# Lower half of the next queries ahead of the reciprocal of the row sums in each group's last slot

## The edit

In the last slot of each group but the eighth, VectorE's lower half of the next group's queries stands ahead of the reciprocal for the head before; the other slots keep their order. No instruction is added or dropped, and no semaphore wait changes its count.

```diff
             for i in slots():
                 g, r = divmod(i, GH)
+                if r == 3 and group_in(g + 1):
+                    query_low(g + 1)
                 if i >= 1:
                     normalise(i - 1)
                 finish_gates(i, (0,))
-                if r == 3 and group_in(g + 1):
-                    query_low(g + 1)
                 dve.wait_ge(s_done, i + 1)
                 v.reduce_max(neg_max[:, i % PROBS:i % PROBS + 1], s_bank[i % 2][:, :], AX_X,
                              negate=True).then_inc(max_ready, 1)
```

## The computation

```python
h = layernorm(x) * (1 + ca) + sa
q = rmsnorm(h @ w_qa) @ w_qb            # 32 heads: 128 plain + 64 rotary dims
kv = h @ w_kva                          # latent keys 64 + rotary 64
scores = q @ k.T * scaling              # per head, 512 keys
attn = softmax(scores)                  # exp(s - max) / row sum
out = (attn @ v) @ w_o
x = x + ga * out
x = x + gb * (layernorm(x) * (1 + cb) + sb) @ (ffn + lora)
```

## The kernel as it stood

| What | Value |
|---|---|
| time, median of 3 runs | 151.16 us |
| profiled execution, span of the slowest core | 149.1 us (cores 147.7 to 149.1) |
| busy: TensorE, VectorE, ScalarE, GpSimd | 91%, 81%, 67%, 60% |
| chain that ended last, shares | PE 38%, DVE 31%, ACT 11%, issue 8%, DMA 7% |
| GpSimd's multiply waited for the reciprocal | 18.9 us, 18 times |
| VectorE's lower query half waited for the upper half | 1.9 us, 3 of 9 times |
| chain of waits, pieces at 37.01 and 88.31 us | DVE q_lo L798, followed by DVE neg_max L904 |

### Profiler output for the unedited kernel

How to read it: one execution, slowest core, us unless ns; L and a number is a source line. 1 busy time by engine, 2 the same in 40 slices (tenths; PEclk the granted TensorE clock), 3 DMA queues, 4 the chain that set the end, 5 groups by cost and what they waited for, 6 DMA issues and landing times.

```text
span 149.1 us, 2615 instructions; the slowest of 8 cores (147.7 to 149.1 us)
## 1 busy us (share of the span) xinstructions
PE 135.2 (91%) x833; PEld 114.0 (76%) x833; DVE 121.4 (81%) x268; ACT 100.1 (67%) x230; POOL 89.8 (60%) x94
## 2 busy tenths in 40 slices
PE   0499988999988998999999999999999979999993
PEld 0298877888776676888788877888878858879993
DVE  0489757958999999999997998999999887777612
ACT  3425586977976598696867759786899587751300
POOL 1000079556856687666658756667798899993300
PEclk9999999999999999999999999999999999999999
DMA  4999997498999981474779207935993910000002
GB/s 107 205 288 322 332 339 243 149 228 274 275 313 323 320 296 41 97 253 43 232 202 338 112 8 144 347 134 169 257 348 101 353 49 0 0 2 0 0 4 70
DMA packets 10526, 27.28 MB, mean 183 GB/s; under 512 B 1552, under 2 KB 2320, under 8 KB 9360
## 3 DMA queue, kind: packets, MB, share of 16 engines
q1 hardware_dynamic: 10080, 26.32, 57.8%
q10 hardware_dynamic: 432, 0.79, 2.3%
HBM read 26.84 MB, written 0.26 MB: 182 GB/s over the span
## 4 chain that ended last, share of the span: by engine, by line
PE 38%; DVE 31%; ACT 11%; issue 8%; DMA 7%; SPq 4%; ACTq 0%; DVEq 0%
DMA wm_a<-in_w_mod_a 7%; DVE neg_max L904 6%; PE ps L551 5%; DVE mod_sum L717 4%; DVE pt_lo L883 3%; PE ps L537 3%; PE ps L581 3%; SPq L325 3%; PE ps L687 2%; PE ps L583 2%; PE ps L582 2%; ACT pt_hi L1121 2%; ACT probs L1141 2%; PE ps L521 2%; PE ps L565 2%
## 5 line engine op out<-in xcount | busy, mean ns | idle before, releaser
L1251 POOL TENSOR_TENSOR wo_lo<-wo_in,wo_hi 128x512 fp32r<-128x512 f32 x28 | 37.2, 1332 | 7.6 <-ACT wo_hi L1096 7.6
L1265 POOL TENSOR_TENSOR probs<-probs,row_rec 128x512 f32<-128x512 f32 x25 | 26.5, 1059 | 19.2 <-DVE row_rec L874 18.9
L1141 ACT ACTIVATE probs<-ps,neg_max 128x512 f32<-128x512 f32 x32 | 22.1, 690 | 12.5 <-DVE neg_max L904 12.5
L883 DVE TENSOR_TENSOR pt_lo<-ps,pt_hi 128x512 fp32r<-128x512 f32 x32 | 21.9, 684 | 2.5 <-ACT pt_hi L1121 2.2
L904 DVE TENSOR_REDUCE neg_max<-ps 128x1 f32<-128x512 f32 x32 | 21.6, 676 | 2.5 <-PE ps L527 2.5
L1121 ACT ACTIVATE pt_hi<-ps 128x512 fp32r<-128x512 f32 x32 | 19.2, 599 | 5.9 <-PE ps L537 5.6
L537 PEld LDWEIGHTS ps<-ident,probs 128*128 128x128 f32 x128 | 15.9, 140 | 4.3
L537 PE MATMUL ps<-ident,probs 128*128 128x128 f32 x128 | 19.1, 272 | 0.0
L1096 ACT ACTIVATE wo_hi<-wo_in 128x512 fp32r<-128x512 f32 x28 | 17.8, 634 | 0.2 <-DMA wo_in<-in_wo_pack 0.2
L581 PE MATMUL ps<-wo_hi,v_lo 128*128 128x512 f32 x28 | 12.3, 438 | 2.3 <-issue 1.3
L521 PE MATMUL ps<-kt_hi,q_hi 128*128 128x512 f32 x32 | 14.2, 445 | 0.1
(11 more groups left out here) (170 smaller groups left out, 323.5 us busy)
## 6 DMA issues: line engine op xcount, KB each, us to landing
wo_in<-in_wo_pack SPq DMA_DIRECT2D x7, 1024.0 KB, 8.1
wq_in<-in_wq_pack SPq DMA_DIRECT2D x8, 512.0 KB, 10.8
wm<-in_w_mod SPq DMA_DIRECT2D x16, 256.0 KB, 6.7
wm_a<-in_w_mod_a SPq DMA_DIRECT2D x8, 256.0 KB, 10.1
rope_in<-in_rope_pack SPq DMA_DIRECT2D x8, 256.0 KB, 9.9
wv_in<-in_wv_pack SPq DMA_DIRECT2D x8, 256.0 KB, 4.2
wo_last<-in_wo_pack SPq DMA_DIRECT2D x1, 1024.0 KB, 8.0
w_ffn_sb<-in_w_ffn SPq DMA_DIRECT2D x1, 1024.0 KB, 10.9
```

What stands on the lines that cost most here:

```text
L883: v.tensor_tensor(pt_lo[:, g % 2, :, h, :], t_bank[i % 2][:, :].rearrange("p (j q) -> p j q", q=P), pt_hi[:, g % 2, :, h, :].bitcast(fp32) ...
L1141: a.activation(probs[:, i % PROBS, :], s_bank[i % 2][:, :], ACT.Exp, bias=neg_max[:, i % PROBS:i % PROBS + 1], accum_out=row_sum[:, i % PR ...
L1251: gp.tensor_tensor(wo_lo[:, m % WO_RING, :], wo_in[:, m // GH % 2, m % GH, :], wo_hi[:, m % WO_RING, :].bitcast(fp32), ALU.subtract).then_ ...
L1265: gp.tensor_tensor(probs[:, n % PROBS, :], probs[:, n % PROBS, :], row_rec[:, n % PROBS:n % PROBS + 1].broadcast_to((P, S)), ALU.mult).the ...
```

## Timing with the edit

Slower: a run takes 2.2% more time than it did.

The changed kernel takes 154.53 us (median, 154.26 to 154.87) against 151.1 us measured beside it: 1.0225 times the time before, with a 95% interval of 1.02 to 1.0251. That is 3.4 us slower, where 151.2 us was forecast and 151.6 us was the upper end of the range.

A forecast was written before the change was run, and what follows sets the result against it. VectorE itself was taken as the limit in most changed slots, its row maximum releasing the exponential. Swap neutral, first group's wait +0.07 us, GpSimd's 0.6 us absorbed: sum +0.07 us, forecast 151.2 us, range 150.8 to 151.6 us.

The forecast's parts named there:

- every changed slot: Seven changed slots: the reciprocal, and GpSimd's multiply with it, comes about 0.6 us later in each, GpSimd being idle until then.
- the swap is neutral on VectorE: Most changed slots: reciprocal (0.07 us) and lower half (0.59 us) delay the row maximum equally in either order.
- the 0.07 us that were forecast: First group's wait for the upper half, at 37.01 us: the reciprocal, formerly in the gap, now delays the maximum 0.07 us.
- the three such waits that the prediction allowed for: VectorE waits for the upper half in at most three slots: at most about +0.2 us, only the first group's on the chain.
- the multiply's results come in time: GpSimd's multiply about 0.6 us late; that head's transposes three slots later, and the next slot's 1.21 us idle time absorbs it.
- nothing of it reaches TensorE: Conclusion on GpSimd's late multiply: idle time takes up the 0.6 us, so no delay reaches TensorE.
- The stated way to the other side: Late multiplies hold up output weights' lower halves or transposes, 0.6 us once: 151.8 us; slower by over 0.2% had chance 0.20.

## Afterwards

### Why the prediction was wrong

The forecast was 151.2 us (150.8 to 151.6) and no measurable difference; measured were 154.53 us.

- **The main cause.** Putting the lower half of the queries first makes the reciprocal, and with it GpSimd's multiply by it, about 0.6 us later in a group's last slot (not in the first and seventh groups', where GpSimd was at work on something else until then, so the prediction's "every changed slot" was five of seven). GpSimd's next instruction, the lower half of the output weights (1.3 us), then runs at the same time as VectorE's modulation sums and VectorE's own multiply of the probabilities. Where GpSimd's instruction comes first they stand still until it ends, and the profile shows them as longer, not as waiting. VectorE's seven multiplies grew from 4.7 to 7.7 us and the first modulation sums from 3.9 to 5.1 us. VectorE's busy time grew by 3.4 us in all and the span by 3.5 us, for VectorE sets the pace there: ScalarE's idle time ahead of its exponentials, which VectorE's row maximum releases, grew from 12.5 to 17.3 us.
- **What shows it.** With VectorE's order as before and only GpSimd's multiply held back until the lower half of the queries was written, the kernel took 154.01 us. With the change in full, but GpSimd's lower half of the output weights ahead of its late multiply in four slots, it took 151.35 us, level with the 151.2 us of the kernel before beside it. With that lower half cut to 16 columns in two heads of each of the first seven groups, the order of before took 149.57 us and the changed order 149.23 us.
- **Right: the swap is neutral on VectorE.** Reciprocal and lower half delay the maximum equally in either order. In the fifth group's last slot (the slot at 88.16 us before, named as the sixth group's ahead of the prediction) the two took 0.67 us after and 0.66 us before. In the first group, where VectorE waits for the upper half, the change cost the 0.07 us that were forecast. Of the three such waits that the prediction allowed for, two lie ahead of the changed slots, at the first group's own queries; a new one of 0.18 us came up in the seventh group's last slot, for another 0.07 us.
- **Right, and misleading: the multiply's results come in time.** GpSimd's multiply is some 0.6 us late, and the idle time of the next slot, 1.21 us before, takes this up: 0.61 us are left. The transposes follow two slots behind the multiply, not three, which is time enough: with the multiply later still (in the third group 0.67 us behind the maximum, against 0.16 us after the change) the time was 151.35 us, so the late probabilities show no cost.
- **The step that failed** is the conclusion from it, that the idle time takes up GpSimd's 0.6 us and "nothing of it reaches TensorE": the cost of GpSimd's delay was put at nothing, and the kernel lost 3.4 us. It asked only who waits for GpSimd's results. It did not ask beside which instructions of VectorE GpSimd's would now run. The trace of before held the price: the same VectorE multiply took 0.49 us in five slots and 1.47 us at 115.25 us, where a lower half of GpSimd had started at 115.14 us (the rows stand below).
- **The stated way to the other side**, transposes or output weights held up once for 0.6 us (151.8 us), named the right instructions but the wrong path. The loss comes several times, and one collision brings on the next: in the third group the sums lost 0.6 us, VectorE's multiply came late by that, and so lost another 0.94 us.

VectorE's long multiply before, and GpSimd's instruction beside it:

```profile
115.25 1.47 DVE L877 TENSOR_SCALAR probs<-probs,row_rec 128x512 f32<-128x512 f32 x1
```
```profile
115.14 1.29 POOL L1251 TENSOR_TENSOR wo_lo<-wo_in,wo_hi 128x512 fp32r<-128x512 f32 x1 [0.55 <-ACT wo_hi L1096]
```

The Trainium skill, in "SBUF — State Buffer", section "Who interferes with whom", says that a VectorE instruction in a two-port mode contends with GpSimd, that the one issued first has the shared ports for its whole instruction, and that the other is blocked. It says that a VectorE instruction with two inputs in SBUF contends with a GpSimd instruction that reads SBUF. The traces here agree: the multiply took 0.49 us alone and 1.43 us behind GpSimd, GpSimd's 1.3 us became 1.56 us where VectorE's multiply came first, and the pair of sums, with two inputs in SBUF, took 1.59 us beside GpSimd's instruction of 16 columns and 2.65 us beside the full one. No run here shows which mode the multiply ran in. It also says that a VectorE instruction with at most one SBUF input, outside the two-port modes, doesn't contend. The lower half of the transposed probabilities, with one input in PSUM, kept its mean of 684 ns before and 682 ns after.

One difference stays open in part: holding GpSimd back alone lost 2.8 us and the change 3.4 us on the slowest core, and the two intervals overlap. In the profiled executions the dies' median cores took 148.5 us before, 150.6 and 150.7 us with GpSimd held back, and 152.0 and 151.9 us with the change. With GpSimd held back fewer collisions show: on four of the eight cores one more multiply kept its 0.49 us, and on seven the first sums took 4.1 us in all instead of 5.1 us. That this is the whole difference isn't shown.

### What to carry to other kernels

Where VectorE and GpSimd both work in SBUF, an instruction that moves on one of them is priced twice: by who waits for its result, and by what the other engine runs at that time. Idle time of GpSimd takes up a delay of its results, but not the collision that the delay brings. Look for one line of VectorE with two durations in the trace before: here 0.49 and 1.47 us told that one collision can cost VectorE's multiply 1.0 us. After the shift of 0.6 us single collisions cost 0.5 to 0.9 us, in some groups and not in others.

### What was not expected of the hardware

A blocked instruction is counted as busy: VectorE's multiply showed 1.43 us "busy" for work of 0.49 us, and no view of waits names GpSimd. Not every overlap costs: before, at 51.32 us, VectorE's multiply began 0.2 us ahead of the recorded end of GpSimd's instruction and still took 0.49 us; these ends are rough, and why it went free stays open. So an engine's busy time can rise by 3.4 us with the same instructions, and the 82% for which VectorE is busy hold time in which it stood still. There may be time to gain in the same place: cutting GpSimd's instruction short in 14 of its 28 cases, which leaves out part of the result, brought the kernel to 149.57 us, 1.6 us below before, though before GpSimd was busy only 60% of the time and the profile shows nothing that waited for those results.
